# A gated cross-attention block with routed experts on one core: the routing of the first six token tiles is finished inside the last attention item, and the one-hot operations, two weight tails and the first turned rows change places

## The chip, the cores and the metric

The kernel runs on one core of a Trainium2 chip. The metric is the time of one execution on the device, in microseconds (us); smaller is better. An engine name stands for one instruction stream: PE is TensorE, DVE is VectorE, ACT is ScalarE, POOL is GpSimd, SP is SyncE, which here only issues transfers. The streams run at the same time and are ordered against each other by semaphores alone. Inside one stream everything is taken in the order in which it is written, and a wait holds back all that stands behind it in that stream.

## What is computed

The input x has 4 x 256 tokens of 256 numbers, held as eight tiles of 128 tokens (tiles 0 to 5 are the first three batches, tiles 6 and 7 the last one). The first half of the reference adds a gated attention block to x: self attention and cross attention to 64 context tokens in each of 8 head groups, both quantised. The second half is a mixture of experts, and the change lies where the first half passes over into it:

```
x = x + tanh(g_xattn[0]) * attention(layernorm(x), context, ...)
xf = layernorm(x).reshape(1024, 256)
scores = sigmoid(xf @ w_router)                 # 8 experts
top_vals, top_idx = top_k(scores, 2)            # divided by their sum
for e in range(8):
    he = silu(xf @ w1[e]) * (xf @ w3[e])        # 256 -> 176
    out = out + combine[:, e:e+1] * (he @ w2[e])
shared = silu(xf @ ws1) * (xf @ ws3) @ ws2      # 256 -> 352 -> 256, every token
x = x + tanh(g_ffn[0]) * (out + shared)
```

## The kernel before

**Attention items.** The attention is cut into 32 items (`ITEMS`), one for each batch and head group. Every engine has its own function `item` in the same order of items. Item 31 is the last one and projects nothing further. Tiles 6 and 7 of x are complete only when DVE has added the projection of item 31 (`accumulate(31)`, L1189).

**Into the mixture.** x is normalised to `xrow` (`moe_input`, L1296), turned by PE (`input_transposes`, L535) and split into a 16-bit head `mhi` and a 16-bit tail `mlo`. PE forms the router's `logits`, ACT takes the sigmoid (`scores_out`, L868), and DVE finds the best and second best expert of each token: `route_first` and `route_second` call `best`, five small operations that wait for each other (L1346 to L1350). This is done in two parts: part 0 for tiles 0 to 5 (`MID` is 6), part 1 for tiles 6 and 7. PE's `ranks` counts with triangular matrices at which place of its expert a token comes, DVE turns that into a block and a lane (`early_lanes` for part 0, `slots` for part 1), and writes for each tile and choice a one-hot table of 128 lanes, `lane_hit` (L1376, 16 of them). Where the list `spare` holds some, `paced` puts one `lane_hit` between two dependent steps. PE multiplies the tables, DVE turns the product into row numbers (`block_rows`, L1478), and `weight_map` (L1471 to L1473) gives the place of each block's weights.

**Shared experts.** They are computed in two halves of 512 tokens and three column tiles each: `up(h, j, par)` and `down(h, j, par)` on PE, `silu_out` and `hidden_heads` on ACT, `hidden` (L1485) and `hidden_tails` (L1490) on DVE. The first half, `up(0, ...)` and `down(0, ...)`, runs around the routing.

**Blocks.** The routed tokens lie in 23 blocks of 128 rows. POOL fetches the rows of each block with an indirect transfer (`fetch_rows`, L1679). Then for each block PE turns the rows (`block_transposes`, L671), multiplies up (`block_up`), turns the result (L690) and multiplies down; ACT and DVE copy and split between them. When all 23 fetches have been issued, POOL sends the 23 results out (`send_sums`, L1684). At the end SP reads them all back (L332), and DVE adds them to x (L1579).

**Weights and SP's queue.** The weights of the mixture come in 12 chunks of 1024 columns through a ring of four slots (`RING`). ACT makes each chunk's head in `whi` (semaphore `f_hi`), DVE its tail in `wlo` with `weight_tails(q)` (L1311, semaphore `f_lo`), and after that the slot is free. SP's stream for this is

```
for q in range(CHUNKS):
    if q < RING: ...
    else:
        heads_done(sp, q - RING)     # f_hi >= pieces(q - RING)
        tails_done(sp, q - RING)     # f_lo >= pieces(q - RING)
    sp.dma_start(ring[:, q % RING, ...], ffn[:, cols])                 # L316
    if q in (5, 8):
        first, end = (0, MID) if q == 5 else (MID, NT)
        sp.wait_ge(s["f_x1"], end)
        ...
        for k in range(2):
            sp.dma_start(copies[:, k, first:end, :], xrow[:, first:end, :])  # L324, rows_out
```

So the two copies of tiles 6 and 7 of `xrow` to memory stand in SP's stream behind the load of chunk 8, and that load waits for the tails of chunk 4. `pieces(4)` is 8: six half chunks and chunk 3 give `f_lo` its first seven counts, `weight_tails(4)` the eighth. POOL begins its fetches when it has the row numbers (`f_rows`) and when `rows_out` has 80, that is 16 for each of the five copies, these two among them:

```
pool.wait_ge(s["f_rows"], 1)
pool.wait_ge(s["rows_out"], 80)
for b in range(BLOCKS): fetch_rows(b)
for b in range(BLOCKS): send_sums(b)
```

The order of every stream is written out by hand.

Of the kernel before, what the change touches and what calls it, by code (L numbers as in the profile page):

```python
# [22 lines left out]
ALU = mybir.AluOpType  # L23
# [30 lines left out]
MID = (B - 1) * S // P  # L54
# [7 lines left out]
def build(nc, x, ctxT, wall, wp, vecs, scal, wr, ffn, consts, places, tri, lanes, rows_hbm, sums_hbm, out):  # L62
    with ExitStack() as ctx:
# [280 lines left out]
        def _(pe):  # L344
# [281 lines left out]
            def ranks(part, first, end):  # L626
# [12 lines left out]
                        last = mm(bank(0, E, 128), up_tri, chosen[:, n, :], False, n == end - 1, skip_group_check=True)  # L639
                last.then_inc(s["f_rank"], 1)  # L640

            up(0, 0, 0)
            out_project(ITEMS - 1)
            ranks(0, 0, MID)
            up(0, 1, 1)
            input_transposes(MID, NT, 5)
            logits(1, MID, NT)
# [13 lines left out]

            address(0)
            down(0, 1, 1)
            down(0, 2, 0)

            def block_transposes(b):

# [34 lines left out]
                last.then_inc(s["g_dn"], 1)  # L702

            block_transposes(0)
            block_transposes(1)
            for b in range(BLOCKS + 2):
                if b < BLOCKS:
# [295 lines left out]
        def _(dve):  # L1003
# [205 lines left out]
            def item(i, par, first=False, project_next=True, transpose_next=True):  # L1209
                maxima(i, 0)  # L1210
                if not first:
                    cross_out(i - 1)
                maxima(i, 1)
                if i == 22:
                    dve.wait_ge(s["f_rs"], 1)
                if i in (22, 23):
                    moe_input(2 * (i - 22), 2 * (i - 22) + 2)
                if ITEMS - 7 <= i < ITEMS - 1:
                    half_tails((i - ITEMS + 7) // 2, (i - ITEMS + 7) % 2)
                inverse(i, 0)  # L1220
                if not first:
                    round_out(i - 1)
                else:
                    proj_tail(4)
                inverse(i, 1)
                if 18 <= i < 22:
                    tile_stats(i - 18)
                    if i == 21:
                        tile_variances(0, 4)
                cross_maxima(i)  # L1230
                if transpose_next:
                    query_heads(i + 1, 0)
                if project_next:
                    sums(i + 2)
                elif transpose_next:
                    input_tails(0)
                cross_inverse(i)
                if project_next:
                    add_eps(i + 2)
                if not transpose_next:  # L1240
                    weight_tails(3)
                if not first:
                    accumulate(i - 1)
                else:
                    proj_tail(5)
                if transpose_next:
                    query_heads(i + 1, 1)
                    if i == 25:
                        dve.wait_ge(s["acc_done"], (B - 1) * G)
                    if i in (25, 26):  # L1250
                        tile_sums(i - 21)
                    if i == 27:
                        tile_means(4)
                        tile_means(5)
                        tile_variances(4, 6)
                    if i == 28:
                        dve.wait_ge(s["f_rs"], 2)
                    if i in (28, 29):
                        moe_input(i - 24, i - 23)
                    key_heads(i + 1)  # L1260
                    key_tails(i + 1)
                else:
                    clear_routing()
                    route_first(0, slice(0, MID))
                cross_tail(i)
                if project_next:
                    normalise(i + 2, par)
# [84 lines left out]
            def route_first(part, t):  # L1352
                dve.wait_ge(s["f_sig"], part + 1)
                best(t, r_s[:, t, :], 0, r_o[:, 0, t, :])

            def route_second(part, t):
                paced(V.scalar_tensor_tensor(r_s2[:, t, :], r_o[:, 0, t, :], -2.0, r_s[:, t, :], ALU.mult, ALU.add))
                best(t, r_s2[:, t, :], 1, r_o[:, 1, t, :])
                paced(V.tensor_tensor(chosen[:, t, :], r_o[:, 0, t, :], r_o[:, 1, t, :], ALU.add))
                if part == 0:  # L1360
# [9 lines left out]
            def lane_hits(t):  # L1370

                return [(k, n) for n in range(t.start, t.stop) for k in range(2)]
# [117 lines left out]
                V.tensor_tensor(hlo[par], hfull[par], hhi[par], ALU.subtract).then_inc(s["f_hlo"], 1)  # L1490

            early, late_ = slice(0, MID), slice(MID, NT)
            weight_tails(4)
            cross_out(ITEMS - 1)
            round_out(ITEMS - 1)
            route_second(0, early)
            accumulate(ITEMS - 1)
            dve.wait_ge(s["acc_done"], ITEMS)
            tile_sums(6)
# [3 lines left out]
            dve.wait_ge(s["f_bn"], bn_n[0] - 1)  # L1503
            tile_means(7)
            tile_variances(MID, NT)
            hidden(0, 0)
            dve.wait_ge(s["f_rs"], 3)
            moe_input(MID, NT)
            early_lanes(early)
            input_tails(1)  # L1510
            hidden_tails(0, 0)
            spare += lane_hits(early)
            route_first(1, late_)
            route_second(1, late_)
            slots(late_)
            weight_map()
            block_rows()
            hidden(1, 1)
            hidden(2, 0)
            hidden_tails(1, 1)  # L1520
            hidden_tails(2, 0)

            def block_tails(b):

# [27 lines left out]
                step(V.tensor_tensor(gates, r_m[:, 0:2, :], r_m[:, 2, :].unsqueeze(1).to_broadcast([P, 2, NT]), ALU.mult))  # L1552

            block_tails(0)
            block_tails(1)
            sums_out(0)
            weight_tails(5)
            for b in range(BLOCKS + 2):
                if b < BLOCKS:
                    block_hidden(b)  # L1560
# [192 lines left out]
```

## Time and profile before

| what | value |
|---|---|
| median of 3 runs | 553.63 us (551.44 to 555.3) |
| the profiled execution | 553.8 us |
| its span, first to last instruction | 552.0 us |
| mean granted TensorE clock | 0.967 |
| busy: PE | 492.0 us, 89% |
| busy: DVE | 450.7 us, 82% |
| busy: ACT | 382.2 us, 69% |
| busy: POOL | 297.6 us, 54% |
| chain that ended last | PE 74%, DVE 11%, DMA 3%, ACT 3%, issue 3%, SPq 2%, POOL 2% |

The attention items fill the span up to about 449 us. From there to about 475 us the routing runs with the first half of the shared experts, then the 23 blocks up to about 527 us, then the second half of the shared experts and the sums. The busy shares are means over these stages. What a stage is bound by is read from the timelines and waits of that stage; all times in them are counted from the span's start. The span and the time of the execution differ by 1.8 us.

### The profile page before, as it was taken

The page shows a single profiled execution, that of the slowest core. Times are in us where ns is not written, and L with a number is a line of the kernel's source. Part 1 is how long each engine was busy: PE and PEld are TensorE (multiplying, and loading weights), DVE is VectorE, ACT ScalarE, POOL GpSimd, SP SyncE. Part 2 cuts the span into 40 slices and gives each one's busy share as a digit, 9 for nine tenths or more (in the row PEclk, how much of TensorE's full clock was granted, in tenths as well). Part 3 has the DMA queues.
Part 4 walks back from the last instruction along what each step waited for, and adds up shares of the span by engine and source line. Part 5 has one row for each costly group of instructions (what it writes and reads, how often), then busy time and mean ns, then how long its engine had stood idle before and what let it go on. Part 6 is the DMA issues. An engine that isn't in the chain of part 4 may idle for free.

```text
span 552.0 us, 12570 instructions
## 1 busy us (share of the span) xinstructions
PE 492.0 (89%) x4333; PEld 394.7 (71%) x4333; DVE 450.7 (82%) x1009; ACT 382.2 (69%) x1055; POOL 297.6 (54%) x345
## 2 busy tenths in 40 slices
PE   3978567799999999999999999999999884889993
PEld 3866556578788878887888788878887752557752
DVE  5976877788888888888889999989999978676536
ACT  1547766678778877887788778878888864476630
POOL 1111025566666665667666757775777510787730
PEclk9989786899999999999999999999999999799999
DMA  7634862210000000000000000000111321444225
GB/s 268 214 92 126 255 187 80 78 39 2 2 2 3 0 2 3 1 2 1 2 2 1 2 1 1 2 1 2 40 40 40 116 77 40 126 156 97 79 86 167
DMA packets 16560, 33.61 MB, mean 61 GB/s; under 512 B 2957, under 2 KB 9617, under 8 KB 16498
## 3 DMA queue, kind: packets, MB, share of 16 engines
q1 hardware_dynamic: 14290, 27.69, 16.4%
q0 software_dynamic: 2208, 5.12, 3.3%
q8 instruction: 36, 0.59, 0.5%
q14 instruction: 26, 0.21, 0.1%
HBM read 25.46 MB, written 6.16 MB: 57 GB/s over the span
## 4 chain that ended last, share of the span: by engine, by line
PE 74%; DVE 11%; DMA 3%; ACT 3%; issue 3%; SPq 2%; POOL 2%; DVEq 0%; POOLq 0%; ACTq 0%
PE ps L346 58%; PE ps L447 7%; PE ps L498 5%; PE ps L504 2%; DMA ring<-in_wall 2%; PE ps L690 1%; DVE wlo L1056 1%; DMA ring<-sums 1%; POOL rstd L1615 1%; SPq L300 1%; SPq L299 1%; PE ps L671 1%; DVE x_sb L1579 1%; DVE plo L1316 1%; DVE late L1376 1%
## 5 line engine op out<-in xcount | busy, mean ns | idle before, releaser
L1630 POOL TENSOR_SCALAR late<-late,rinv 128x256 f32<-128x256 f32 x128 | 70.9, 566 | 88.8 <-DVE rinv L1173 88.8
L346 PE MATMUL ps<-whi,xq 128*128 128x128 f16 (+1 forms) x512 | 93.7, 250 | 1.9 <-DVE wlo L1056 1.1
L346 PE MATMUL ps<-wlo,xq 128*128 128x128 bf16 (+1 forms) x512 | 90.4, 249 | 0.0
L1621 POOL TENSOR_TENSOR qklo<-q,late 128x512 bf16<-128x512 f32 x64 | 74.2, 1159 | 17.3 <-DVE late L1153 17.3
L826 ACT ACTIVATE late<-ps,negmax 128x256 f32<-128x256 f32 x128 | 59.5, 470 | 34.1 <-DVE negmax L1165 34.1
L1615 POOL TENSOR_TENSOR rstd<-var,mhalf 128x10 f32<-128x10 f32 x32 | 64.1, 2004 | 27.4 <-DVE var L1136 27.4
L729 ACT ACTIVATE q<-ps,aff 128x512 f32<-128x512 f32 (+2 forms) x98 | 71.3, 729 | 8.0 <-PE ps L402 4.4
L346 PE MATMUL ps<-late,vuse 128*128 128x256 f32 x256 | 69.2, 398 | 1.0 <-ACT late L729 1.0
L447 PE MATMUL ps<-cst,xn 128*128 128x128 f32 x320 | 53.4, 284 | 8.0 <-DVE xn L1144 3.4
L346 PE MATMUL ps<-phi,catq 128*128 128x256 f16 x256 | 57.7, 273 | 1.2 <-DVE catq L1207 1.2
L346 PE MATMUL ps<-plo,catq 128*128 128x256 bf16 x256 | 57.6, 272 | 0.0
L346 PEld LDWEIGHTS ps<-late,vuse 128*128 128x128 f32 x256 | 44.8, 194 | 16.3 <-ACT late L729 11.2
L346 PEld LDWEIGHTS ps<-whi,xq 128*128 128x128 f16 x512 | 50.9, 99 | 6.6 <-issue 1.7
L346 PEld LDWEIGHTS ps<-wlo,xq 128*128 128x128 f16 x512 | 50.8, 99 | 4.1
L1132 DVE TENSOR_REDUCE var<-sq 128x10 f32<-128x1280 f32 x32 | 47.5, 1485 | 6.8 <-ACT sq L803 6.8
L346 PE MATMUL ps<-cst,ring 128*128 128x128 f32 x256 | 34.0, 296 | 15.3 <-DMA ring<-in_wall 15.3
L729 ACT ACTIVATE late<-ps 128x512 f32<-128x512 f32 (+1 forms) x72 | 43.3, 602 | 6.1 <-PE ps L346 5.9
L729 ACT ACTIVATE late<-ps,sm 128x256 bf16<-128x256 f32 x64 | 26.8, 470 | 29.6 <-PE ps L346 29.6
L346 PE MATMUL ps<-whi,plo 128*128 x184 | 43.2, 293 | 2.2 <-issue 1.1
L346 PEld LDWEIGHTS ps<-cst,ring 128*128 128x128 f32 x256 | 33.3, 212 | 16.1 <-issue 9.6
L1165 DVE TENSOR_REDUCE negmax<-ps 128x2 f32<-128x512 f32 x64 | 43.4, 680 | 0.6 <-PE ps L346 0.6
L802 ACT ACTIVATE sq<-ps 128x1024 f32<-128x1024 f32 x32 | 32.8, 1024 | 14.3 <-PE ps L346 14.3
(201 smaller groups left out, 1331.7 us busy)
## 6 DMA issues: line engine op xcount, KB each, us to landing
ring<-in_wall SPq DMA_DIRECT2D x16, 512.0 KB, 4.1
ring<-in_ffn SPq DMA_DIRECT2D x11, 512.0 KB, 3.7
ring<-in_wp SPq DMA_DIRECT2D x8, 512.0 KB, 4.4
ring<-sums SPq DMA_DIRECT2D x8, 256.0 KB, 5.0
rows<-stage SPq DMA_DIRECT2D x2, 768.0 KB
x_sb<-in_x SPq DMA_DIRECT2D x1, 1024.0 KB, 5.8
vxhi<-phi SPq DMA_DIRECT2D x8, 128.0 KB, 2.3
vxlo<-plo SPq DMA_DIRECT2D x8, 128.0 KB, 2.4
```

Source lines behind the costliest of these rows:

```text
L346: return nc.tensor.matmul(o, lhsT, rhs, start=start, stop=stop, **k)
L447: last = nc.tensor.transpose(bank(bk, P, h * S + t * P), xn[:, par, blk * D:(blk + 1) * D], ident)
L498: last = nc.tensor.transpose(bank(3 + h, P, tc * S + t * P), prob[:, (2 * h + t) * S + tc * P:(2 * h + t) * S + (tc + 1) * P], ident)
L504: last = nc.tensor.transpose(bank(6, P, h * P), probx[:, 2 * h * SC:(2 * h + 2) * SC], ident)
L729: return nc.scalar.activation(o, i, ACT.Identity, **k)
L802: nc.scalar.activation(flat_sq[:, 0:8 * D], ps[:, base:base + 2, :].rearrange("p a b -> p (a b)"), ACT.Square, scale=D ** -0.5)
L826: last = nc.scalar.activation(prob[:, n * S:(n + 1) * S], bank(3 + h, S, (n % 2) * S), ACT.Exp, bias=negmax[:, n:n + 1], accum_out=rsum[:, ...
L1132: V.tensor_reduce(var[:, :], flat_sq[:, :].rearrange("p (g d) -> p g d", d=D), AX, ALU.add).then_inc(s["red_done"], 1)
L1165: V.tensor_reduce(negmax[:, 2 * h:2 * h + 2], bank(3 + h).rearrange("p (t s) -> p t s", t=2), AX, ALU.max, negate=True).then_inc(s["max_do ...
L1615: PL.tensor_tensor(rstd[:, :], var[:, :], mhalf[:, :], ALU.pow).then_inc(s["pow_done"], 1)
L1621: PL.tensor_tensor(qklo[:, cols], q32[:, cols], qk[:, cols], ALU.subtract).then_inc(s["qlo_done"], 1)
L1630: last = PL.tensor_scalar(prob[:, cols], prob[:, cols], rinv[:, n:n + 1], 1.0, ALU.mult, ALU.mult)
```

## The change

Nothing is computed differently; two instructions less stand in DVE's order only because neighbours of one kind are printed together. Seven places move:

- On PE `ranks(0)` goes ahead of `up(0, 0)` and the projection of item 31, and `down(0, 2)` goes behind the turning of block 0.
- On DVE the second scores of part 0 are taken inside item 31, and `route_second` of part 0 goes ahead of item 31's rounding.
- `early_lanes` of part 0 follows that rounding at once.
- Seven of the twelve `lane_hit` of tiles 0 to 5 are placed in threes and twos in the stretch behind it (`some_hits`); five stay for `paced`.
- `hidden(0, 0)` goes behind `moe_input`, and `hidden(1, 1)` and `block_rows` go ahead of `weight_map`.
- `weight_tails(4)` goes from the head of this stretch to its end.
- `weight_tails(5)` goes from behind `sums_out(0)` to between `block_tails(0)` and `block_tails(1)`.

```
@@ tensor @@
+            ranks(0, 0, MID)
             up(0, 0, 0)
             out_project(ITEMS - 1)
-            ranks(0, 0, MID)
             up(0, 1, 1)
...
             down(0, 1, 1)
-            down(0, 2, 0)
...
             block_transposes(0)
+            down(0, 2, 0)
             block_transposes(1)
@@ vector, item @@
                     route_first(0, slice(0, MID))
+                    second_scores(slice(0, MID))
                 cross_tail(i)
...
+            def second_scores(t):
+                paced(V.scalar_tensor_tensor(r_s2[:, t, :], r_o[:, 0, t, :], -2.0, r_s[:, t, :], ALU.mult, ALU.add))
+
             def route_second(part, t):
-                paced(V.scalar_tensor_tensor(r_s2[:, t, :], r_o[:, 0, t, :], -2.0, r_s[:, t, :], ALU.mult, ALU.add))
                 best(t, r_s2[:, t, :], 1, r_o[:, 1, t, :])
@@ vector, behind item 31 @@
             early, late_ = slice(0, MID), slice(MID, NT)
-            weight_tails(4)
+            route_second(0, early)
             cross_out(ITEMS - 1)
             round_out(ITEMS - 1)
-            route_second(0, early)
+            early_lanes(early)
+            spare += lane_hits(early)
+
+            def some_hits(count):
+                for _ in range(count):
+                    emit(lane_hit(*spare.pop(0)))
+
+            some_hits(3)
             accumulate(ITEMS - 1)
...
             tile_variances(MID, NT)
-            hidden(0, 0)
+            some_hits(2)
             dve.wait_ge(s["f_rs"], 3)
             moe_input(MID, NT)
-            early_lanes(early)
+            hidden(0, 0)
+            some_hits(2)
             input_tails(1)
             hidden_tails(0, 0)
-            spare += lane_hits(early)
             route_first(1, late_)
+            second_scores(late_)
             route_second(1, late_)
             slots(late_)
+            hidden(1, 1)
+            block_rows()
             weight_map()
-            block_rows()
-            hidden(1, 1)
             hidden(2, 0)
             hidden_tails(1, 1)
             hidden_tails(2, 0)
+            weight_tails(4)
...
             block_tails(0)
+            weight_tails(5)
             block_tails(1)
             sums_out(0)
-            weight_tails(5)
```

Three places of the order matter below. On DVE, behind the last operation of item 31 (L1182, `cross_tail`), before; L1311 is `weight_tails(4)`, L1196 to L1207 are the rounding of item 31, and L1357 on is `route_second`:

```order
L1182 TENSOR_TENSOR pxTlo<-ps,pxThi 128x256
L1311 TENSOR_TENSOR wlo<-ring,whi 128x1024
L1196 TENSOR_TENSOR late<-ps,sm8 128x512
L1202 TENSOR_SCALAR late<-late 128x1024
L1204 TENSOR_SCALAR late<-late 128x1024
L1207 TENSOR_SCALAR catq<-late 128x1024
L1357 SCALAR_TENSOR_TENSOR xn<-xn 128x48
L1346 TENSOR_REDUCE xn<-xn 128x6
```

and in the changed kernel, whose line numbers are one to three higher here (L1358 is the second scores, L1347 to L1365 `route_second`):

```order
L1358 SCALAR_TENSOR_TENSOR xn<-xn 128x48
L1182 TENSOR_TENSOR pxTlo<-ps,pxThi 128x256
L1347 TENSOR_REDUCE xn<-xn 128x6
L1348 TENSOR_TENSOR xn<-xn 128x48
L1349 TENSOR_TENSOR xn<-xn,cst 128x48
L1350 TENSOR_REDUCE xn<-xn 128x6
L1351 TENSOR_TENSOR xn<-xn 128x48
L1362 TENSOR_TENSOR xn<-xn 128x48
L1364 TENSOR_REDUCE xn<-xn 128x8
L1365 CAST xn<-xn 128x8
L1196 TENSOR_TENSOR late<-ps,sm8 128x512
```

The tails of chunk 4 are gone from here, and eight routing steps stand ahead of the rounding. On DVE again, the end of the stretch in the changed kernel (L1469 ends `slots`, L1488 is `hidden`, L1481 `block_rows`, L1474 to L1476 `weight_map`, L1493 `hidden_tails`, L1312 `weight_tails`, L1538 `block_tails`, L1557 `sums_out`):

```order
L1469 TENSOR_TENSOR xn<-place,xn 128x368
L1488 TENSOR_TENSOR kxhi<-ps,xq 128x512
L1481 TENSOR_SCALAR xn<-ps 128x23
L1474 TENSOR_TENSOR xn<-place,xn 128x184
L1475 TENSOR_REDUCE xn<-xn 128x23
L1476 TENSOR_SCALAR xn<-xn 128x23
L1488 TENSOR_TENSOR kxhi<-ps,xq 128x512
L1493 TENSOR_TENSOR kxlo<-kxhi,kxlo 128x512 x2
L1312 TENSOR_TENSOR wlo<-ring,whi 128x1024
L1538 TENSOR_TENSOR plo<-ps,plo 128x256
L1312 TENSOR_TENSOR wlo<-ring,whi 128x1024
L1538 TENSOR_TENSOR plo<-ps,plo 128x256
```

The first L1312 row is chunk 4, which stood some 75 instructions earlier, the second is chunk 5. On SP nothing moves; its order in both kernels, with the semaphores that it waits for, is here from chunk 4 on (four loads of chunks 0 to 3 stand ahead; L321 and the first L324 row are the copies of tiles 0 to 5):

```order
L316 DMA ring<-in_ffn 128x1024 [waits f_lo,f_hi] x2
L321 DMA rows<-stage 1x256 [waits f_x1]
L324 DMA rows<-stage 128x6x256 x2
L316 DMA ring<-in_ffn 128x1024 [waits f_lo,f_hi] x3
L324 DMA rows<-stage 128x2x256 [waits f_x1]
L324 DMA rows<-stage 128x2x256
```

The row with x3 is the loads of chunks 6, 7 and 8, and behind it stand the two copies of tiles 6 and 7.

## Rows read from the trace of the kernel before

**Rows 1.** Chain of waits, time order, behind the blocks: start us, us, what.

```profile
530.85 3.04 DMA sums<-plo,xn
...
535.45 5.15 DMA ring<-sums
```

**Rows 2.** Timeline of SP, 448.5 to 470: start us, us, engine, line, operation.

```profile
448.96 0.33 SPq L316 DMA_DIRECT2D ring<-in_ffn  x1
...
457.02 0.89 SPq L324 DMA_DIRECT2D rows<-stage  x2
```

**Rows 3.** Timeline of POOL, 468 to 532; idle time before, and its releaser, in brackets.

```profile
468.67 1.22 POOL L1679 DMA_INDIRECT phi<-rows,xn  x1 [12.45 <-DVE xn L1478]
470.20 0.98 POOL L1679 DMA_INDIRECT phi<-rows,xn  x1 [0.31 <-issue]
...
486.55 1.90 POOL L1679 DMA_INDIRECT phi<-rows,xn  x1 [0.30 <-issue]
...
501.12 1.02 POOL L1684 DMA_INDIRECT sums<-phi,xn  x1 [0.30 <-issue]
...
526.51 0.98 POOL L1684 DMA_INDIRECT sums<-plo,xn  x1 [1.16 <-ACT plo L729]
528.28 0.98 POOL L1684 DMA_INDIRECT sums<-plo,xn  x1 [0.79 <-ACT plo L729]
...
530.85 0.98 POOL L1684 DMA_INDIRECT sums<-plo,xn  x1 [0.30 <-issue]
```

**Rows 4.** Timeline of DVE, 447 to 480.

```profile
447.65 1.22 DVE L1311 TENSOR_TENSOR wlo<-ring,whi 128x1024 bf16<-128x1024 f32 x1
...
451.33 0.20 DVE L1346 TENSOR_REDUCE xn<-xn 128x6 f32<-128x48 f32 x1
...
453.48 0.75 DVE L1189 SCALAR_TENSOR_TENSOR x_sb<-ps,pscale,x_sb 128x512 f32<-128x512 f32 x1 [0.25 <-PE ps L346]
...
459.90 0.17 DVE L1346 TENSOR_REDUCE xn<-xn 128x2 f32<-128x16 f32 x1 [0.17 <-ACT xn L868]
...
463.91 0.17 DVE L1447 TENSOR_SCALAR xn<-ps 128x8 f32<-128x8 f32 x1 [0.26 <-PE ps L346]
...
467.34 0.35 DVE L1471 TENSOR_TENSOR xn<-place,xn 128x184 f32<-128x184 f32 x1
...
469.66 1.35 DVE L1490 TENSOR_TENSOR kxlo<-kxhi,kxlo 128x512 bf16<-128x512 f32 x2
...
479.09 0.33 DVE L1534 TENSOR_TENSOR sq<-ps,sq 128x176 f32<-128x176 f32 x1
```

**Rows 5.** Timeline of PE, 448 to 477.

```profile
448.93 0.60 PE L346 MATMUL ps<-xq,whi 128*128 128x512 f16 x2
...
453.34 0.30 PE L346 MATMUL ps<-xn,tri_sb 128*128 128x48 f16 x6
...
470.41 0.40 PE L346 MATMUL ps<-whi,kxlo 128*128 128x256 f16 x1 [2.53 <-DVE kxlo L1490]
...
475.13 0.60 PE L671 MATMUL ps<-cst,phi 128*128 128x128 f32 x4
476.64 0.32 PE L346 MATMUL ps<-whi,plo 128*128 x1 [0.91 <-DVE plo L1526]
```

**Rows 6.** DMA issues by line, two windows: count, KB each, us to landing.

```profile
ring<-in_ffn SPq DMA_DIRECT2D x1, 512.0 KB, 3.6
...
phi<-rows,xn POOLq DMA_INDIRECT x1, 3.1
```

**Rows 7.** DMA by window: us, length, granted PE clock, DMA share, GB/s.

```profile
452.00:452.25 0.25, 1.00 0.22 66
...
459.50:459.75 0.25, 1.00 0.16 49
...
532.50:532.75 0.25, 1.00 0.14 34
```

**Rows 8.** Busy time by window: PE, PEld, DVE, ACT, POOL, granted PE clock, DMA share, GB/s.

```profile
470.00:472.00 2.00, 1.59 (x8) 1.17 (x9) 1.01 (x2) 0.28 (x1) 1.50 (x2) 0.50 0.26 76
```

## What is forecast, and how

> **What bounds the kernel now.** I read the chain of waits first, then the timelines of the engines in the stretch that the change touches, then the queue of SP, then POOL up to the end.
>
> The chain of waits shows what the end hangs on: POOL's last send at 530.85, 3.04 us until it has landed, then the read back of all sums, which begins at 535.45 and takes 5.15 us [rows 1]. So whatever moves the last send moves the end by as much. POOL's timeline shows why the last send stands where it does. From the first fetch at 468.67 to the last send at 530.85 are 62.2 us, and in them POOL pauses beyond its usual 0.30 us between transfers only twice: 1.16 us and 0.79 us, 1.35 us too much together [rows 3]. POOL's 46 transfers in a row and PE's chain of blocks are therefore nearly equally long; POOL has 1.35 us of slack. **The first fetch of rows sets the end, all but 1.35 us.** Before the change that fetch waits for DVE's row numbers (12.45 us idle, released by L1478), since the copies of tiles 6 and 7 to memory were issued at 457.02 to 457.91 [rows 2] and moved their last bytes by 459.75 [rows 7].
>
> **The change, part by part.** I walk down the streams and carry the lateness against before.
>
> 1. *Routing of part 0 earlier.* From L1346 at 451.33 to PE's `ranks` at 453.34 the eight steps of `route_second` take 2.0 us [rows 4, 5]. They now start where the tails of chunk 4 did, at 447.65 [rows 4], so PE may rank at 449.65. The ranks take about 0.15 us of PE's queue (453.34 to the next product), so `up(0, 0)` starts at 449.8 instead of 448.93 [rows 5]: 0.9 us late, and so are the projection of item 31 and its accumulation, 454.4 for 453.48 [rows 4]. The second scores inside item 31 cost nothing: DVE idled there for ACT. `early_lanes` and three hits fit before 454.4.
> 2. *`hidden(0, 0)` behind `moe_input`.* ACT's copy of it stands ahead of ACT's copy of the turned tiles 6 and 7. One such DVE operation is 0.7 us (half of 1.35) [rows 4]; PE's turning hides part of it, so the cost is between 0 and 0.7, I take 0.4. Part 1 of the routing starts 1.3 us late: 461.2 for 459.90.
> 3. *Fewer hits in the routing of part 1.* Twelve steps with a hit each take from 459.90 to 463.91, less some 0.3 us for PE's ranks: 0.31 us each; a step alone takes 2.0 / 8 = 0.25 us or a little less, being smaller. Seven steps lose their hit: 0.4 to 0.7 us, I take 0.7. `slots` starts at 464.5 for 463.91, and ends 0.6 us late: 467.95 for 467.34 [rows 4].
> 4. *The rest up to the tails of chunk 4.* Behind it stand the same operations as before in another order; before, they took from 467.34 to 469.66 + 1.35 = 471.0, 3.7 us [rows 4]. Now they end at about 471.6. The row numbers come ahead of the weight map, so at 468.7, with POOL ready to fetch at 469.1.
> 5. *`weight_tails(4)` at the end.* 1.22 us [rows 4]: done at 472.8 instead of 448.87. This is the part that decides. Before, SP issued the load of chunk 8 at 448.96, 0.09 us after those tails [rows 2, 4]. SP's stream is unchanged, so that load now goes out at 472.9, and **the two copies of tiles 6 and 7, whose data are ready since about 457.9, stand behind it** and go out at 473.2. POOL may not fetch before they have landed.
> 6. *When they land.* Lower bound, if the load beside them costs nothing: 457.02 to 459.75 for the bytes [rows 2, 7], and then the receipt. For this the last send serves: its bytes were through at 532.75 and it had landed at 530.85 + 3.04 = 533.9 [rows 1, 7], 1.1 us later. So 3.8 us, 477.0. Upper bound, if the bytes of the load go first: it lands 3.6 us after its issue [rows 6], 476.5; then some 1.8 us of bytes and 1.1 us of receipt, 479.4. Both loads share the same DMA engines, so I take the upper half, 478.3, and the first fetch at 478.4 instead of 468.67: **9.7 us late** (bounds 8.4 and 10.7).
> 7. *POOL to the end.* 62.2 us less the 1.35 us of pauses, which vanish, is 60.85 us. The last send starts at 478.4 + 60.85 = 539.25, against 530.85: **8.4 us late** (bounds 7.1 and 9.4).
> 8. *PE beside it.* The first rows land 3.1 us after their fetch [rows 6], 481.5. They are turned ahead of `down(0, 2)`, as the change wants, but PE then still has those 12 products: 24 took from 470.41 to 475.13 [rows 5] at a granted clock of 0.50 [rows 8], which is the lower of its two levels, 1.2 GHz, after an almost idle stretch. It has been idle again since 473.5, so 2.4 us more; `block_up(0)` starts at about 484.7 for 476.64 [rows 5]. `sums_out(0)` behind it no longer has the tails of chunk 5 beside it, so the first gated product comes at 486.9 for 479.09 [rows 4]: 7.8 us late. That is less than POOL's 8.4, so POOL decides. Without the wait in part 6 this reordering of PE would have had something to give; now it only refills an empty engine.
>
> The sum is 553.8 + 8.4 = 562.2 us, against the profiled execution's own 553.8, which stands 0.2 us above the median of the three runs. I forecast 562.0 us.
>
> The Trainium skill, "DMA: Bandwidth & Descriptors", in "Anatomy of one DMA", has a fixed cost of about 2.0 us and bytes over 436 GB/s. By that, load and copies together, 1.05 MB, would be through 4.4 us after 472.9, at 477.3, and the sum would be 1.0 us smaller, an estimate of 561.2. I keep to the rows, since they have the copies alone at 3.8 us.
>
> **The rivals.**
>
> *A. The forecast:* the copies are held behind chunk 8 and POOL's row of transfers ends last, 560.9 to 563.2. Chance 0.65.
>
> *B. Fewer slow fetches.* The 23 fetches took 501.12 - 468.67 = 32.4 us, where 23 at the usual 1.25 us (0.95 and 0.30) would be 28.8: a few are slow, up to 1.90 us [rows 3], at times when DVE makes weight tails. If the later fetches escaped that, POOL would gain up to 3.7 us and PE's chain would decide, at 7.8 us, or 6.5 with copies at their lower bound: 560.3 to 561.6. Against it: the tails of chunks 6 to 11 are made inside the block loop, which moves along with the fetches. Chance 0.13. The Trainium skill, "GPSIMD Engine Reference", "Specifications", says that POOL shares its access to SBUF with VectorE and is disturbed by operations with two inputs there, which a weight tail is; the slow fetch agrees with it.
>
> *C. A slow start of the blocks.* If the granted clock stays at 0.50 [rows 8] into the first blocks, each block's 12 products of 0.15 us take twice as long, 1.8 us more a block. PE is within 0.6 us of POOL, so two such blocks make the lateness 7.8 + 3.6 = 11.4: 563 to 565. For it: PE is nearly empty for 7 to 8 us before 481.5. Against it: after 470.41 the clock was back within about 4.5 us of steady work. Chance 0.10.
>
> *D. The other side: the copies are not held.* If the copies could pass the waiting load, for instance because the wait for the tails holds back the transfer alone and not SP's queue behind it, they would go out at 457.9 and be in memory long before 469.1. Then the first fetch is 0.4 us late, POOL's 60.85 us put the last send at 529.95 at the earliest, and turning block 0 ahead of `down(0, 2)` saves about the 0.91 us that PE waited before 476.64 [rows 5]: 552.9 to 553.8, no change. It decides by whether SP's copies are issued before about 464. For it: data and receivers are ready, and all else of the change costs only 0.6 us of routing. Against it: before, SP issued its load 0.09 us after the tails that it waited for, so the queue itself waits. Chance 0.07.
>
> The Trainium skill's page "DMA: Bandwidth & Descriptors", "Anatomy of one DMA", puts a semaphore wait on the issuing sequencer, before dispatch; by that rule D cannot happen, and the 0.09 us agree.
>
> *E.* The same as A with each step at its cheap end, below 559.2. Chance 0.05.
>
> **How the numbers follow.** About 1% is what a measurement of this kernel can tell from no change, so the bounds are 548.1 and 559.2. Slower: A, B and C, 0.88. Within 1%: E and nearly all of D, 0.10, and faster 0.02. The range takes A with its bounds, B, and C up to 565: 559.5 to 565.0.
>
> **What would show each step.** In the changed kernel's profile: SP issues one chunk load and then the two copies near 473 (part 5), with no copies near 457; POOL's idle time before its first fetch is about 10 us longer and ends near 478.4 (part 6); the sends follow each other with 0.30 us between them, the two longer pauses gone (part 7); `up(0, 0)` starts near 449.8 and the accumulation of item 31 near 454.4 (part 1); `slots` starts near 464.5 (parts 2 and 3). PE has a gap of some 8 us between `down(0, 1)` and the first turned rows, with a granted clock of 0.50 around it (part 8). Copies near 458 would make the forecast wrong, a send that waits for ACT at the end would put PE in POOL's place, and so would a low clock beyond 486.

## The result: 1.7% slower, and the profile after

The changed kernel takes 563.41 us (median of 6 runs, 562.41 to 565.95) against 554.55 us before (6 runs). The ratio is 1.0173 with a 95% interval of 1.0151 to 1.0194. On another chip it was 1.0206 (1.0186 to 1.0225, e5 below). The forecast of 562.0 us was 1.4 us short, and the time lies inside 559.5 to 565.0.

The profiled execution took 564.05 us, with a span of 562.2 us. Item 31 does not end at the same time in every profile. So from here on I count from the start of its last operation on DVE, `cross_tail` (L1182), which lies between 446.1 and 448.8 us in the fourteen profiles of this study: 447.31 before, 446.87 after. I call this a time "behind item 31".

The timeline of SP in the changed kernel (start us, us, engine, line, operation) shows the held copies. The first row merges the loads of chunks 7 and 8 (444.45 and, by the chain below, 473.32):

```profile
444.45 29.20 SPq L316 DMA_DIRECT2D ring<-in_ffn  x2
473.69 0.95 SPq L324 DMA_DIRECT2D rows<-stage  x2
```

Before, the copies went out at 457.02, and chunk 8's load at 448.96 [rows 2]. Now both leave together, 0.4 us apart. The chain of waits of the changed kernel (start us, us, what) runs through them, as it never did before:

```profile
472.09 1.15 DVE wlo L1312
...
473.32 0.33 SPq L316
...
473.69 0.44 SPq L324
...
474.17 4.57 DMA rows<-stage
478.75 0.02 issue
478.77 0.02 POOLq L1702
478.79 0.84 issue
479.63 3.06 DMA phi<-rows,xn
```

The reader sees each link: the tails of chunk 4 (L1312), the load that waited for them, the copy behind it, its landing at 478.74, and then 0.84 us in which POOL prepares its first transfer. The waits of POOL say the same in one row (engine, line, waited for: us, times, longest):

```profile
POOL phi L1691 <- DMA rows<-stage: 23.0, 1, 23.0
```

It waited 12.45 us for the row numbers before [rows 3]. The timeline of POOL from the first fetch to the last send:

```profile
479.63 1.22 POOL L1691 DMA_INDIRECT phi<-rows,xn  x1 [22.98 <-DMA rows<-stage]
...
496.64 1.90 POOL L1691 DMA_INDIRECT phi<-rows,xn  x1 [0.30 <-issue]
...
512.46 1.02 POOL L1696 DMA_INDIRECT sums<-phi,xn  x1 [0.30 <-ACT phi L729]
...
538.67 0.98 POOL L1696 DMA_INDIRECT sums<-plo,xn  x1 [0.69 <-issue]
...
541.25 0.99 POOL L1696 DMA_INDIRECT sums<-plo,xn  x1 [0.30 <-issue]
```

Against [rows 3], of the two long pauses at the end one of 0.69 us is left. It is again a wait for PE's chain of blocks: ACT's copy of that block's result ends at about 537.9 us, 0.8 us ahead of the send at 538.67, as one ended at 527.5, 0.8 us ahead of the send at 528.28, in the kernel before. The slow fetches come with the weight tails again. In the timeline of PE the empty stretch is the 8.69 us ahead of the first turned rows, and the products on both its sides take 0.42 us where the same take 0.27 us at full clock:

```profile
473.62 0.42 PE L346 MATMUL ps<-whi,kxlo 128*128 128x256 f16 x1
482.73 0.69 PE L670 MATMUL ps<-cst,phi 128*128 128x128 f32 x2 [8.69 <-DMA phi<-rows,xn]
```

**The account behind item 31.** The first fetch comes 479.63 - 446.87 = 32.8 us behind it, before 21.4 us: 11.4 us later. The last send comes 94.4 us behind it, before 83.5: 10.8 us later. That is 1.96% of 553.8 us, between the two ratios measured.

**Two paths to the end.** PE's blocks came late by as much as POOL's sends. The first operation of DVE for the second half of the shared experts waits for PE behind the last block:

```profile
532.61 0.69 DVE L1485 TENSOR_TENSOR kxhi<-ps,xq 128x512 f32<-128x512 f32 x1 [4.30 <-PE ps L346]
543.01 0.69 DVE L1488 TENSOR_TENSOR kxhi<-ps,xq 128x512 f32<-128x512 f32 x1 [4.30 <-PE ps L346]
```

The first row is the kernel before, the second the changed one: 85.3 and 96.1 us behind item 31, 10.8 us later. Behind that, DVE meets the sums that SP has read back. As long as it waits for them, POOL's path is the longer one, by that wait. The rows show that place in the kernel before, in the changed kernel, and in a second profile of the changed kernel (e5 below):

```profile
540.62 1.80 DVE L1579 SCALAR_TENSOR_TENSOR x_sb<-ring,xn,x_sb 128x256 f32<-128x256 f32 x4 [1.12 <-DMA ring<-sums]
550.84 1.79 DVE L1591 SCALAR_TENSOR_TENSOR x_sb<-ring,xn,x_sb 128x256 f32<-128x256 f32 x4 [0.93 <-DMA ring<-sums]
549.75 3.50 DVE L1591 SCALAR_TENSOR_TENSOR x_sb<-ring,xn,x_sb 128x256 f32<-128x256 f32 x8
```

So the late rows delay both paths, and which of them arrives last is a matter of about 1 us. In e5 DVE does not wait at all, and the chain that ended last there runs through PE's blocks.

### The profile page after: what moved, and what is told of

Same layout as the page of the kernel before. It is cut to its first block, busy times and chain, and to the rows that moved or that the text cites. A ratio compares the mean times of both kernels' runs of the same rounds, so it can differ in the third digit from the quotient of the medians.

```text
span 562.2 us, 12564 instructions
## 1 busy us (share of the span) xinstructions
PE 494.0 (88%) x4328; PEld 395.9 (70%) x4333; DVE 451.5 (80%) x1009; ACT 382.1 (68%) x1055; POOL 298.0 (53%) x345
## 4 chain that ended last, share of the span: by engine, by line
PE 69%; DVE 10%; issue 5%; DMA 5%; POOL 4%; ACT 4%; SPq 2%; DVEq 0%; POOLq 0%; ACTq 0%
PE ps L346 54%; PE ps L447 6%; PE ps L498 5%; PE ps L504 2%; POOL sums L1696 2%; DMA ring<-in_wall 2%; DVE wlo L1056 1%; DMA ring<-sums 1%; POOL rstd L1627 1%; SPq L300 1%; PE ps L689 1%; SPq L299 1%; DMA rows<-stage 1%; DVE x_sb L1591 1%; PE ps L670 1%
## 5 line engine op out<-in xcount | busy, mean ns | idle before, releaser
L802 ACT ACTIVATE sq<-ps 128x1024 f32<-128x1024 f32 x32 | 32.8, 1024 | 14.3 <-PE ps L346 14.3
```

The costliest lines, as they stand in the source:

```text
L802: nc.scalar.activation(flat_sq[:, 0:8 * D], ps[:, base:base + 2, :].rearrange("p a b -> p (a b)"), ACT.Square, scale=D ** -0.5)
```

## The experiments

All ratios are against the kernel before on the same chip. e1 to e4 ran together, so did e5 to e8 and e9 to e12. "First fetch" and "last send" are us behind item 31 in the profile; the excess is what the 23 fetches took over 0.95 us each, and the pauses are what POOL waited over 0.30 us between two transfers.

| kernel | ratio (95%) | first fetch | excess | pauses | last send |
|---|---|---|---|---|---|
| before | 1 | 21.4 | 3.6 | 1.35 | 83.5 |
| changed | 1.0173 (1.0151 to 1.0194) | 32.8 | 4.0 | 0.4 | 94.4 |
| e1 copies ahead | 1.0006 (0.9992 to 1.0019) | 22.6 | 5.2 | 0 | 85.0 |
| e2 late tails only | 1.0114 (1.0090 to 1.0138) | 31.4 | 2.8 | 0 | 91.5 |
| e3 tails at head | 1.0036 (1.0017 to 1.0054) | 23.3 | 4.4 | 0 | 85.0 |
| e4 down first | 1.0159 (1.0132 to 1.0187) | 32.7 | 2.6 | 0 | 92.6 |
| e5 changed again | 1.0206 (1.0186 to 1.0225) | 32.9 | 4.0 | 0.4 | 94.6 |
| e6 copies before load | 1.0149 (1.0123 to 1.0175) | 30.5 | 3.5 | 0 | 91.2 |
| e7 hidden first | 1.0007 (0.9992 to 1.0022) | 22.2 | 5.3 | 0 | 84.8 |
| e8 mixed | 0.9999 (0.9985 to 1.0012) | 22.1 | 5.3 | 0 | 84.7 |
| e9 block first only | 0.9986 (0.9973 to 0.9999) | 21.4 | 3.6 | 1.3 | 83.5 |
| e10 late half | **0.9968 (0.9949 to 0.9987)** | 21.2 | 3.8 | 0.4 | 82.6 |
| e11 and split tails | 0.9983 (0.9968 to 0.9997) | 21.2 | 1.7 | 2.6 | 82.8 |
| e12 split tails only | 0.9996 (0.9979 to 1.0013) | 21.3 | 2.5 | 3.8 | 84.9 |

One regularity holds in all fourteen rows: last send less first fetch less excess less pauses is 57.2 to 57.3 us (of the unrounded numbers). POOL's 46 transfers have a fixed length, and only the start, the slow fetches and the pauses vary. This divides up the row; it does not say what made a pause.

The last send gives the end only to within about 1 us: from it to the end of the span are 21.2 us before, 21.0 in the changed kernel, and 19.3 (e1) to 21.5 us (e10, e11) in all. Where the chain of waits shows these steps, the last send landed after 2.08 us in e1, e7 and e8 and after 2.7 to 3.0 us in the others, and the last part of the read back took 4.3 to 5.7 us; why they differ was not tried.

### Is it the held copies?

**e1, the changed kernel with the copies ahead of the wait for the tails of chunk 4:**

```
-                if q in (5, 8):
+                if q in (5, 7):
                     first, end = (0, MID) if q == 5 else (MID, NT)
```

> The changed kernel, but SP issues the two copies of tiles 6 and 7 of xrow one chunk earlier, behind the load of chunk 7 and ahead of the wait for the tails of chunk 4. Everything else of the change stays, the late tails too. Held copies (my theory): the copies go out near 458, the first fetch waits for the row numbers again and starts near 469.5 to 470.5, and the time falls from 563.4 to 553 to 556, within 1% of the kernel before. Late routing as the cause (rival: the reordered ranks, the hidden products and the low clock around 461 make the loss): the time stays within 2 us of 563. Slow PE at the block start as the cause (rival): 560 to 563, since PE's order is the same.

554.51 us, ratio 1.0006. SP and POOL in its timelines:

```profile
458.15 0.90 SPq L324 DMA_DIRECT2D rows<-stage  x2
...
470.18 1.22 POOL L1691 DMA_INDIRECT phi<-rows,xn  x1 [12.83 <-DVE xn L1481]
```

The copies leave at 458.15, and the releaser of the first fetch is the row numbers again. With the late tails still in place and every other part kept, the whole loss in time is gone. The rivals of late routing and of a slow PE at the block start fall as its cause. The last send is still 1.5 us later behind item 31 than before; in this profile its landing and the read back took 1.9 us less (2.08 and 4.26 us for 3.04 and 5.15), which hides it.

**e2, the kernel before with only `weight_tails(4)` moved to the end:**

```
             early, late_ = slice(0, MID), slice(MID, NT)
-            weight_tails(4)
...
             hidden_tails(2, 0)
+            weight_tails(4)
```

> The kernel before with one edit of the change alone: the tails of chunk 4 are moved from the head of the stretch behind the second hidden tails. Held copies: those tails end near 472 (a little earlier than in the changed kernel, since the routing is not late), the copies go out 0.8 us later, the first fetch starts near 478 and the time is 7 to 9 us over the kernel before, 561 to 564. Late routing as the cause: no loss, 553 to 555, or a gain of about 1 us since 1.2 us of DVE work leave the path of item 31.

561.32 us, 6.3 us over the kernel before by the ratio, a little less than the 7 to 9 us expected. The one edit does most of the damage, with the copies at 473.27 and the first fetch released by them (22.49 us of idle). It is less than in the changed kernel, since the routing there is later too (31.4 for 32.8 us) and the row longer by 1.6 us.

**e3, the changed kernel with the tails of chunk 4 back at the head:**

```
             early, late_ = slice(0, MID), slice(MID, NT)
+            weight_tails(4)
             route_second(0, early)
...
             hidden_tails(2, 0)
-            weight_tails(4)
```

> The changed kernel with the tails of chunk 4 put back at the head of the stretch, all else of the change kept. Held copies: the copies go out near 459, the first fetch starts near 470 to 471.5 (the 1.2 us of tails now stand ahead of the second routing and so of the ranks that PE waits for), and the time is 554 to 557. Late routing as the cause: 563 to 565, as the routing becomes 1.2 us later still.

555.83 us, ratio 1.0036, the first fetch at 470.28. This is the other way to free the copies, and it agrees. It is still 2 us slower than the kernel before. The tails now hold up the ranks (the accumulation of item 31 comes 8.2 us behind `cross_tail`, before 6.2), but that alone does not show the 2 us: the last send stands at 85.0 us as in e1, which lost nothing. In the profiles the two differ behind it, where the landing and the read back took 1.6 us longer in e3.

### What does the load beside the copies cost?

**e6, the changed kernel with the copies issued ahead of chunk 8's load, both still behind the wait:**

```
+                if q == 8:
+                    first, end = MID, NT
+                    sp.wait_ge(s["f_x1"], end)
+                    copies = rows_hbm[0:2 * B * S, :].rearrange("(k n p) d -> p k n d", k=2, p=P)
+                    for k in range(2):
+                        sp.dma_start(copies[:, k, first:end, :], xrow[:, first:end, :]).then_inc(s["rows_out"], 16)
                 cols = chunk(q)
                 sp.dma_start(ring[:, q % RING, 0:cols.stop - cols.start], ffn[:, cols]).then_inc(ld_raw[q % RING], 16)
-                if q in (5, 8):
+                if q == 5:
```

> The changed kernel, but SP issues the two copies ahead of chunk 8's load, both still behind the wait for the tails of chunk 4. This prices the load beside the copies. Copies alone as in the forecast's lower bound (3.8 us from the first issue): the first fetch comes 1.2 to 1.7 us earlier than in the changed kernel, and the time is 1 to 1.5 us less, 562. If load and copies share the engines evenly whatever their order: no change, 563.4.

561.05 us, ratio 1.0149 against 1.0206 for e5, the changed kernel beside it: 3.2 us less, more than I expected. Its chain of waits:

```profile
473.93 0.38 SPq L320
...
474.34 2.71 DMA rows<-stage
477.06 0.02 issue
477.08 0.02 POOLq L1708
477.10 0.84 issue
477.94 3.02 DMA phi<-rows,xn
```

From their first issue the copies land in 3.1 us, where they took 5.05 us (473.69 to 478.74) behind the load, and 5.2 us in e5. They were not alone, as the load followed 0.93 us behind them, and still they beat the forecast's lower bound of 3.8 us. In that bound the bytes took 2.7 us, so the receipt of 1.1 us added to them, which came from the last send, was too long for these. The 0.84 us of POOL stand again. The first fetch is 2.5 us earlier than in e5, and the row is 1.0 us shorter.

### Does POOL's row alone decide the end?

**e4, the changed kernel with `down(0, 2)` back ahead of the turning of block 0** (and **e5**, the changed kernel unaltered, run with the next set):

```
             down(0, 1, 1)
+            down(0, 2, 0)
...
             block_transposes(0)
-            down(0, 2, 0)
             block_transposes(1)
```

> The changed kernel with down(0, 2) put back ahead of the turning of block 0, so that PE does it while it waits for the first rows. POOL's row of transfers decides the end: no change against the changed kernel, 562.5 to 563.8, though the first block starts 2 us earlier on PE. PE's chain of blocks decides: 2 to 2.5 us faster than the changed kernel, 561 to 561.5.

> The changed kernel once more, beside the three others on the same chip: the first fetch 31 to 33 us behind the last operation of item 31 on DVE (it was 32.8), the time 562 to 564. If the down(0, 2) placement matters (e4 had a row of transfers of 59.9 us against 61.6 here), this one is over e4 by up to 1.5 us in the ratio; if it does not, both ratios agree within their intervals, 1.015 to 1.019.

e4 took 563.63 us, 1.0159, and e5 564.85 us, 1.0206. The intervals just touch, and from the changed kernel's first ratio of 1.0173 e4 does not differ clearly, so the times leave a gain open. The profiles show one: the first fetch is in the same place (32.7 and 32.9), and the last send is 2.0 us earlier in e4. So "no change" holds for the time as far as it can be told, and not for the row. Both paths became shorter: PE's blocks end 2.1 us earlier (94.3 for 96.4 us to the first `hidden` of the second half), and POOL's row has 1.4 us less excess and no pause. In e5 POOL waits for PE's chain at the pause, 0.4 us beyond the usual, and DVE does not wait for the sums, so there a shorter row of POOL alone would have brought nothing, and a shorter chain of PE alone 0.4 us at the last send. So POOL's row does not decide alone. The two are linked, because the weight tails move with PE's chain of blocks, and a fetch is slow when it begins inside one. The timelines of DVE and POOL in e10 show two such pairs:

```profile
479.23 1.21 DVE L1311 TENSOR_TENSOR wlo<-ring,whi 128x1024 bf16<-128x1024 f32 x1
...
483.99 1.23 DVE L1311 TENSOR_TENSOR wlo<-ring,whi 128x1024 bf16<-128x1024 f32 x1 [0.18 <-ACT whi L729]
```

```profile
479.53 1.74 POOL L1679 DMA_INDIRECT phi<-rows,xn  x1 [0.30 <-issue]
...
484.07 1.96 POOL L1679 DMA_INDIRECT phi<-rows,xn  x1 [0.30 <-issue]
```

The first begins 0.30 us into a tail that runs until 480.44 and takes 0.79 us too long; the second begins 0.08 us into one that runs until 485.22 and takes 1.01 us too long. Each loses nearly the rest of the tail. It is so in every profile with whole tails: every fetch behind the first that took over 1.0 us began inside a weight tail or a hidden tail, and lost what was left of that operation less 0.1 to 0.15 us. A fetch that was already running when a tail began lost nothing (484.05 us before, 0.95 us long, with a tail from 484.11). The Trainium skill, "GPSIMD Engine Reference", "Specifications", has POOL and VectorE share their access to SBUF, with contention for operations of two SBUF inputs; the trace agrees, with these 0.79 and 1.01 us.

**e11 and e12, the tails of chunks 5 to 11 in two halves**, on e10 and on the kernel before:

```
-                V.tensor_tensor(wlo[:, cols], ring[:, q % RING, 0:cols.stop - cols.start], whi[:, cols], ALU.subtract).then_inc(s["f_lo"], 1)
+                mid = cols.start + (cols.stop - cols.start) // 2
+                for a, z in ((cols.start, mid), (mid, cols.stop)) if q >= 5 else ((cols.start, cols.stop),):
+                    last = V.tensor_tensor(wlo[:, a:z], ring[:, q % RING, a - cols.start:z - cols.start], whi[:, a:z], ALU.subtract)
+                last.then_inc(s["f_lo"], 1)
```

> The kernel of e10 with the tails of chunks 5 to 11 made in two halves of 512 columns each. In all profiles so far a fetch was slow when it began while a tail was running, by nearly the rest of that tail. If POOL gets its turn between two operations of DVE, no fetch loses more than about 0.6 us: the excess over 0.95 us a fetch falls from some 4 to 5 us to 2 to 2.5, POOL's row from 62 to about 60 us, and the time by 1 to 2 us against e10. If DVE keeps POOL out across neighbouring operations: no change against e10, or 0.2 us more for seven more operations.

> The kernel before with the same split of the tails and nothing else. If a fetch waits for the running DVE operation only: the excess falls from 3.6 to about 2 us; since PE's chain is only 1.35 us behind POOL's in the kernel before, at most a part of that reaches the end: 0 to 0.7 us faster, and POOL's pauses grow by what the fetches gain. If not: no change.

The excess fell about as expected, from 3.8 to 1.7 us and from 3.6 to 2.5 us. The time did not: 552.96 us (0.9983) where e10 had 551.79 us, and 553.76 us (0.9996). The pauses took it all back, 2.6 and 3.8 us, for example in e11

```profile
526.99 0.98 POOL L1687 DMA_INDIRECT sums<-plo,xn  x1 [1.16 <-ACT plo L729]
528.76 0.99 POOL L1687 DMA_INDIRECT sums<-plo,xn  x1 [0.78 <-ACT plo L729]
```

where POOL waits for the blocks' results from ACT, so PE's chain is the bound. In e12's profile it had even grown longer: the last send is 1.3 us later than in the kernel before. That profiled execution took 555.98 us, 2.2 us more than the median of its kernel, so this 1.3 us may not be typical, and why the chain was longer was not tried.

### What of the rest of the change?

**e7, the kernel of e1 with `hidden(0, 0)` back ahead of `moe_input`; e8, besides, `ranks(0)` behind `up(0, 0)`:**

```
-            some_hits(2)
+            hidden(0, 0)
             dve.wait_ge(s["f_rs"], 3)
             moe_input(MID, NT)
-            hidden(0, 0)
-            some_hits(2)
+            some_hits(4)          # 5 in e8
```

```
-            ranks(0, 0, MID)
             up(0, 0, 0)
+            ranks(0, 0, MID)      # e8 only
             out_project(ITEMS - 1)
```

> The copies-ahead kernel (e1), with hidden(0, 0) back ahead of moe_input and four hits behind it. It undoes the part that I priced at 0.4 us and that came with a low clock of PE around 462 to 464. If the longer idle of PE ahead of the late logits brought the low clock on: PE stays at 1.0 in that stretch, up(0, 2) takes 1.3 us less, the late ranks no longer wait for it and the first fetch comes about 1.5 us earlier behind item 31 than in e1 (22.6 us), near 21.1. The time falls by 0.5 to 1.5 us against e1. If the clock's fall has another cause (ranks ahead of up(0, 0)): it stays low, and the gain is 0.4 us at most.

> The kernel of e7 and, besides, ranks(0) on PE behind up(0, 0) instead of ahead of it, and five hits in one go. PE's 0.9 us of waiting for the second routing vanish, since up(0, 0) fills them: accumulation of item 31 within 0.3 us of where the kernel before has it, the first fetch 20.3 to 20.8 us behind the last operation of item 31 (21.4 before, 22.6 in e1), the time 552.5 to 553.5, 0.3 to 1.3 us faster than the kernel before.

e7 took 554.00 us, 1.0007, where e1 had 1.0006: no gain. The first fetch came 0.4 us earlier, which is the 0.4 us that the forecast had priced, and not the 1.5 us that a recovered clock would have brought. PE still ran at 0.50 from about 461 to 464; the row of the changed kernel for it (busy us of PE, PEld, DVE, ACT, POOL, granted clock, DMA share, GB/s) is

```profile
462.00:463.00 1.00, 1.00 (x4) 0.44 (x3) 0.90 (x6) 0.30 (x1) 0.00 (x0) 0.50 0.00 0
```

and it was 1.00 there in the kernel before. e8 took 553.76 us, 0.9999, also short of its 0.3 to 1.3 us. Its accumulation of item 31 came 6.95 us behind item 31, not 6.4: the rounding begins behind eight routing steps, and DVE idles 0.46 us between two of its steps, which it does in 0.10 us in the kernel before:

```profile
450.54 0.69 DVE L1196 TENSOR_TENSOR late<-ps,sm 128x512 bf16<-128x512 f32 x1 [0.21 <-DVE xn L1365]
451.69 0.43 DVE L1202 TENSOR_SCALAR late<-late 128x1024 f16<-128x1024 bf16 x1 [0.46 <-DVE late L1196]
```

So PE's projection waits 0.48 us for it, and the first fetch came at 22.1 us, not at 20.3 to 20.8. The low clock came in every profile of a kernel that finishes the routing of part 0 ahead of the rounding (the changed kernel, e1, e3 to e8), and in none of the others (the kernel before, e2, e9 to e12). Which of PE's gaps brings it on stays open: e7 shortened the one ahead of the late logits from 1.81 to 1.42 us and e8 besides the one at the ranks from 0.65 to 0.48 us, and it stayed. The gap that is longer in all eight than in the six others is the one ahead of the turning of tiles 6 and 7, 1.02 us for 0.79; it was not tried.

**e9, the kernel before with block 0 turned ahead of `down(0, 2)`; e10, the late half of the change on the kernel before:**

```
# e9 and e10, PE
             down(0, 1, 1)
-            down(0, 2, 0)
             block_transposes(0)
+            down(0, 2, 0)
# e10, DVE
             slots(late_)
-            weight_map()
-            block_rows()
             hidden(1, 1)
+            block_rows()
+            weight_map()
...
             block_tails(0)
+            weight_tails(5)
             block_tails(1)
             sums_out(0)
-            weight_tails(5)
```

> The kernel before with the change's PE part alone: block 0 is turned ahead of down(0, 2). PE's 0.91 us of waiting before the first block go, since ACT and DVE split block 0 behind down(0, 2). If POOL's row of transfers were all that counts, at most its 1.35 us of pauses can come back: 0 to 1.3 us faster, 552.5 to 554. If the phase of the weight tails against the fetches counts (e4 against e5 made 2.6 us): the slow fetches add up to more or less than the 3.6 us before and the time moves by as much, in either direction, within 2 us.

> The kernel before with the late half of the change alone: hidden(1, 1) and the row numbers ahead of the weight map, the tails of chunk 5 between the two splits of blocks 0 and 1, and block 0 turned ahead of down(0, 2). Tails of chunk 4 and all of the routing stay. The first fetch comes 0.2 to 0.5 us earlier behind item 31 than the 21.4 us before, the pauses of POOL at the end vanish. POOL's row alone: 552 to 553.5. If the gain on PE only moves the tails onto more fetches: 553.5 to 555.

e9 took 553.14 us, 0.9986, with an interval that barely leaves 1 out; in its profile nothing moved. e10 took 551.79 us, **0.9968 (0.9949 to 0.9987)**, about 1.8 us faster than the kernel before and the fastest of all that were run. Its last send is 0.9 us earlier behind item 31, from 0.2 us at the first fetch and 0.9 us fewer pauses, less 0.2 us of excess. The half of the change that works on the blocks is sound. It was buried under the copies, but not under them alone: e1 has this half and its copies are free, and it is no faster than the kernel before. Its first fetch comes 1.4 us later than in e10, and its fetches have 1.4 us more excess. So the rest of the change took the gain back.

## Why the prediction was right, and which steps missed

- *The first fetch sets the end, by POOL's row.* The first half is shown: e1, e2, e3 and e6 move the end with the first fetch. The second half is not: PE's blocks start from the same rows and end as late (see part 8).
- *Parts 1 and 2, `ranks` first and `hidden(0, 0)` later.* The accumulation is 7.03 us behind item 31 for 6.17, 0.9 us late as forecast; the routing of part 1 starts 1.2 us late, forecast 1.3. The 0.4 us for `hidden(0, 0)` is what e7 gave back.
- *Part 3, fewer hits.* The term itself held: the twelve steps took 2.9 us for 3.5. But `slots` starts 1.4 us late, not 0.6. **This step missed**: the ranks of part 1 waited 1.26 us for PE, which was still in `up(0, 2)` at half clock. The forecast had expected the low clock only around the blocks.
- *Part 4, the rest up to the tails.* 3.7 us, as forecast (468.39 to 472.09).
- *Part 5, the copies behind chunk 8.* Shown by e1, e2 and e3. The copies left at 473.69, 16.7 us after the 457.02 of before; 473.2 was forecast and 473.69 measured, 0.9 us more when counted behind item 31. The Trainium skill, "DMA: Bandwidth & Descriptors", "Anatomy of one DMA", has a semaphore wait on the issuing sequencer; by that rule rival D was ruled out, and the trace agrees: no copy passed the waiting load.
- *Part 6, the landing.* 5.05 us from the first copy's issue, forecast 5.1. The lower bound was too high: ahead of the load it is 3.1 us (e6). **The term left out** is the 0.84 us of POOL between the landing and its first transfer; I took 0.1 us. With the 0.9 us of part 5 it explains the first fetch, 11.4 us late for 9.7 forecast, beyond the bound of 10.7. "Anatomy of one DMA" in "DMA: Bandwidth & Descriptors" of the Trainium skill fits 2.0 us and bytes over 436 GB/s to transfers that POOL issues; SP issues these. An estimate by it makes 3.2 us of the two copies, near the 3.1 us measured, and 4.4 us of load and copies, where the trace has 5.4 us from the load's issue at 473.32.
- *Part 7, POOL to the end.* 61.6 us for 60.85: the forecast had both pauses vanish and the excess stay, but 0.4 us of pause was left and the excess was 0.4 us more. The last send was 10.8 us late for 8.4, above the bound of 9.4.
- *Part 8, PE beside it.* The gap of 8.7 us and the half clock around it came as forecast, but the clock returned only near 488. **This step missed** in its conclusion that PE is 0.6 us less late than POOL, 7.8 for 8.4 us. The first gated product came 9.9 us late behind item 31 and the end of the blocks 10.8 us late, exactly as much as POOL's last send. Two things that the forecast had named as signs against itself, a low clock beyond 486 and a send held up by ACT at the end, were both there, each small: about 2 us at the low clock and 0.4 us of pause. Where the blocks lost their last 1.0 us was not tried. The forecast also did not see that PE's chain acts on POOL's row through the tails (e4).
- *Rival C* came true in part: the low clock reached into block 0, and in e5 PE's path ended last, but PE never came near the 3 us beyond POOL that it asked for: at the end of the blocks both are 10.8 us late. *Rival B* did not, the slow fetches moved along.

Two errors of the same sign made 1.7 us at the first fetch. The medians stand 8.9 us apart in the first comparison and 11.4 us in that of e5, where the forecast had 8.4, so it came out too small in both. That the forecast of 562.0 us is only 1.4 us short is partly luck. The first comparison has the smaller of the two differences; the profiles of that pair are 10.2 us apart, and the 11.4 us of e5 on the 553.6 us from which the forecast started would have been 565.0, the upper end of the range.

## What to carry to other kernels

When a piece of work is moved to a later place, ask not only who reads what it makes but which slot, buffer or count it sets free, and then read the whole queue behind whoever waits for that: here a subtraction of 1.2 us was put off by 24 us, and what paid for it were two copies that had nothing to do with it. A transfer that is needed soon should not stand in a queue behind one that waits for a free slot. Where two engines end within 1 us of each other, a gain on one is worth at most that difference, and the price of one can depend on the timing of the other. When both start from the same late transfer, expect both to be late by it, and do not build a forecast on which of them ends last.

## What was not expected of the hardware

- After the wait for the copies, POOL needed 0.84 us until its first indirect transfer, in the changed kernel, e2, e4, e5 and e6 alike.
- An indirect fetch that begins while DVE subtracts two SBUF tensors takes longer by the rest of that operation less 0.1 to 0.15 us, up to 1.0 us of 1.2 us; one that is already running is not slowed. Halving the operation cut the excess of 23 fetches from 3.8 to 1.7 us.
- PE's granted clock fell to 0.50 for about 3 us from near 461 in the changed kernel, after gaps of 0.65, 1.02 and 1.81 us between 448.5 and 460, where the kernel before has gaps of 0.79 and 1.48 us and kept 1.00; the cause is open.
- The same copies of 256 KB each landed 3.1 us after their issue with a load of 512 KB behind them (e6), and 5.05 to 5.24 us when they stood 0.4 us behind that load.
